# Window attention on eight cores: the reciprocals of the softmax totals move from VectorE to GpSimd, as a power of minus one

### What is the reference?

```python
def _gn(v, G=32, eps=1e-5):           # group norm over the image
    g = v.reshape(B_, H_, W_, G, C_ // G)
    m, s = mean(g), var(g)            # over axes 1, 2, 4
    return ((g - m) / jnp.sqrt(s + eps)).reshape(v.shape)

# x: (4, 256, 256, 192) float32; windows of 8x8, shifted by 4; 6 heads of 32
xw = windows(roll(_gn(x)))
xd = xw.reshape(b, nh, nw, 4, 2, 4, 2, c).max(axis=(4, 6))   # 16 keys a window
q, k, v = xq @ Wq + bq, xd @ Wk + bk, xd @ Wv + bv
attn = einsum('hbwpc,hbwqc->hbwpq', q * scale, k) + bias
attn = where(mask, -inf, attn)
probs = softmax(attn, axis=-1)                               # over 16 keys
out = einsum('hbwpq,hbwqc->hbwpc', probs, v) @ Wo + bo
return x + unroll(out)
```

### What does the change do?

GpSimd waits for the totals instead of for the reciprocals, raises them to the power of minus one itself (a tensor of minus ones, set up once, is the exponent), waits for its own result, and scales. VectorE's reciprocal goes, and its totals of the next block wait for GpSimd's power to have read the buffer.

```diff
-        total, inverse = (sb(n, [128, WH * HEADS]) for n in ("total", "inverse"))
+        total, inverse, minus_one = (sb(n, [128, WH * HEADS]) for n in ("total", "inverse", "minus_one"))
...
             done(nc.gpsimd.memset(power[:], -0.5))
+            done(nc.gpsimd.memset(minus_one[:], -1.0))
...
             def scale_probs(n):
-                pool.wait_ge(v_inv, n + 1)
+                pool.wait_ge(v_sum, n + 1)
+                nc.gpsimd.tensor_tensor(inverse[:], total[:], minus_one[:], ALU.pow).then_inc(g_inv, 1)
+                pool.wait_ge(g_inv, n + 1)
                 flat = scores[n % 2][:].rearrange("p g h n -> p (g h) n")
                 nc.gpsimd.tensor_tensor(flat, flat, inverse[:, :, None].to_broadcast([128, WH * HEADS, NK]),
                                         ALU.mult).then_inc(g_probs, 1)
...
             def totals(n):
                 dve.wait_ge(a_exp, n + 1)
                 if n:
-                    dve.wait_ge(v_inv, n)
+                    dve.wait_ge(g_inv, n)
                 nc.vector.tensor_reduce(total[:], scores[n % 2][:].rearrange("p g h n -> p (g h) n"), AX.X,
                                         ALU.add).then_inc(v_sum, 1)
-
-            def invert_totals(n):
-                dve.wait_ge(v_sum, n + 1)
-                if n:
-                    dve.wait_ge(g_probs, n)
-                nc.vector.reciprocal(inverse[:], total[:]).then_inc(v_inv, 1)
...
                 if inside(j):
                     totals(j)
-                    invert_totals(j)
```

More of the change, by code:

```diff
@@ L187, in attention_kernel @@
         p_mean, p_var, p_fold, g_rstd = (sem(n) for n in ("p_mean", "p_var", "p_fold", "g_rstd"))
-        g_z, g_keys, g_low, g_probs = (sem(n) for n in ("g_z", "g_keys", "g_low", "g_probs"))
+        g_z, g_keys, g_low, g_inv, g_probs = (sem(n) for n in ("g_z", "g_keys", "g_low", "g_inv", "g_probs"))
         a_keys, a_kv, a_fk, a_fv, a_exp, a_p = (sem(n) for n in ("a_keys", "a_kv", "a_fk", "a_fv", "a_exp", "a_p"))
         v_half, v_pool = sem("v_half"), sem("v_pool")
-        v_kv, v_fv, v_max, v_sum, v_inv, v_p, v_y = (
-            sem(n) for n in ("v_kv", "v_fv", "v_max", "v_sum", "v_inv", "v_p", "v_y"))
+        v_kv, v_fv, v_max, v_sum, v_p, v_y = (
+            sem(n) for n in ("v_kv", "v_fv", "v_max", "v_sum", "v_p", "v_y"))
         p_kv, p_fk, p_fv, p_s, p_sub, p_t, p_av = (
```

### What does the profiler show before the change?

One profiled execution on the slowest core, in us unless ns is written; L12 is line 12 of the kernel. 1 busy time (PEld: TensorE's weight loads), 2 busy tenths in 40 slices (PEclk: granted clock), 3 DMA queues, 4 the chain that ended last, 5 costly groups with the idle time before them and its releaser, 6 DMA issues.

```text
span 608.0 us, 22197 instructions; the slowest of 8 cores (599.2 to 608.0 us)
## 1 busy us (share of the span) xinstructions
PE 408.2 (67%) x10151; PEld 332.9 (55%) x7783; DVE 490.2 (81%) x867; ACT 286.1 (47%) x578; POOL 330.5 (54%) x618
## 2 busy tenths in 40 slices
PE   0001000000268999999989989899998899899984
PEld 0000000000146887788768868787887787688764
DVE  2688988899736898898969988888998888699873
ACT  0000000000035777667657767667776667577741
POOL 7000000000076788787858886777887778668820
PEclk9999999999978999999989999999999999899996
DMA  8999999999605799797868796999779889959754
GB/s 232 321 352 343 346 331 345 343 341 347 232 2 125 174 216 254 198 239 210 211 174 242 216 231 182 211 238 224 207 233 220 206 226 195 222 165 250 175 148 141
DMA packets 81866, 140.88 MB, mean 232 GB/s; under 512 B 9570, under 2 KB 58980, under 8 KB 75620
## 3 DMA queue, kind: packets, MB, share of 16 engines
q1 hardware_dynamic: 80640, 138.45, 81.9%
q10 hardware_dynamic: 1124, 1.01, 0.7%
HBM read 76.50 MB, written 25.17 MB: 167 GB/s over the span
## 4 chain that ended last, share of the span: by engine, by line
PE 60%; issue 5%; DVE 2%; SPq 2%; POOL 1%; ACT 1%; DMA 1%; POOLq 0%; ACTq 0%; DVEq 0%
PE ps L638 46%; PE ps L647 9%; PE ps L758 4%; SPq L226 1%; DMA vw<-folded_v 1%; DVE folded_v L509 1%; DVE x_buf L538 1%; POOL pooled_b L306 1%; ACT folded_k L596 0%; DVE pl L532 0%; ACT kv L589 0%; SPq L217 0%; ACT folded_v L604 0%; DVE total L521 0%; POOL pooled_a L306 0%
## 5 line engine op out<-in xcount | busy, mean ns | idle before, releaser
L596 ACT ACTIVATE folded_k<-ps 128x1024 f32<-128x1024 f32 (+1 forms) x128 | 96.8, 808 | 91.2 <-PE ps L638 91.2
L478 DVE BATCH_NORM_STATS2 stats<-stat_x 128x6 f32<-128x512 f32 x192 | 116.8, 676 | 28.3 <-DMA stat_x<-stat_source 28.2
L582 ACT ACTIVATE kh_a<-pooled_a 128x128 f16<-128x128 f32 x64 | 19.9, 311 | 191.8 <-POOL pooled_b L306 191.5
L638 PE MATMUL ps<-ph,vw 96*128 96x64 f16 (+1 forms) x2048 | 94.3, 198 | 4.3 <-issue 2.6
L638 PEld LDWEIGHTS ps<-ph,vw 96*128 96x128 f16 (+1 forms) x2048 | 79.4, 106 | 26.7 <-issue 24.4
L509 DVE TENSOR_TENSOR folded_v<-ps,folded_v 128x768 f16<-128x768 f32 (+1 forms) x128 | 87.2, 723 | 2.6 <-ACT folded_v L604 2.5
L502 DVE SCALAR_TENSOR_TENSOR kv<-ps,kv 128x384 f16<-128x384 f32 x64 | 35.7, 558 | 62.4 <-ACT kv L589 62.4
L647 PE MATMUL ps<-pl,vw 96*128 96x64 f16 (+1 forms) x1024 | 84.3, 195 | 0.0
L350 POOL TENSOR_TENSOR rstd<-spread,power 128x2 f32<-128x2 f32 x1 | 0.7, 722 | 151.4 <-DVE spread L492 151.4
L604 ACT ACTIVATE folded_v<-ps 128x768 f16<-128x768 f32 (+1 forms) x128 | 76.3, 648 | 11.9 <-PE ps L638 4.9
L638 PE MATMUL ps<-part,same_group 128*128 128x1 f32 x2 | 0.6, 363 | 115.3 <-DVE part L441 115.3
(11 more groups left out here) (106 smaller groups left out, 1083.8 us busy)
## 6 DMA issues: line engine op xcount, KB each, us to landing
stat_x<-stat_source SPq DMA_DIRECT2D x48, 1024.0 KB, 21.5
vw<-folded_v SPq DMA_DIRECT2D x384, 96.0 KB, 3.7
x_buf<-x SPq DMA_DIRECT2D x64, 384.0 KB, 6.2
y<-x_buf SPq DMA_DIRECT2D x64, 384.0 KB, 4.3
wkv<-Wkv ACTq DMA_DIRECT2D x1, 384.0 KB, 13.1
wq<-Wqt ACTq DMA_DIRECT2D x1, 256.0 KB, 17.1
wo<-Wo ACTq DMA_DIRECT2D x1, 192.0 KB, 8.5
out_bias<-out_bias_hl ACTq DMA_DIRECT2D x8, 0.4 KB, 6.3
```

Of the source, the lines that this page charges most:

```text
L478: last = nc.vector.bn_stats(stats[span][:, at:at + 6], stat_x[k][:, BN * b:BN * b + BN])
L582: nc.scalar.activation(kh_a[k][:], pooled_a[k][:], ACT.Copy)
L596: last = nc.scalar.activation(to, given, ACT.Copy)
L638: return nc.tensor.matmul(o, left, right, start=start, stop=stop, skip_group_check=True)
```

### How fast was the old version?

| what | us |
|---|---|
| median of 3 runs (lowest, highest) | 608.66 (608.51, 612.22) |
| the profiled execution's own time | 609.73 |
| span of its slowest core | 608.0 (cores: 599.2 to 608.0) |
| busy in the span: TensorE matmul | 408.2 (67%) |
| busy: VectorE | 490.2 (81%) |
| busy: ScalarE | 286.1 (47%) |
| busy: GpSimd | 330.5 (54%) |

### What did the forecast say?

The prediction took GpSimd to set the pace instead of TensorE: a round of 5.38 + 1.5 (power) + 0.1 (wait) = 6.98 us, 0.58 us more in each of 64 steps, 37 us in all, so 646 us, range 606 to 740.

### Faster or slower?

The edit cost 30.1% of the run time.

The changed kernel took 792.96 us (median of 4 runs, 791.09 to 795.49) against 610.44 us for the kernel before (median of 4): a ratio of 1.3006, 95% interval 1.2935 to 1.3078. One of those four runs, of 620.93 us, was in a slower state of the chip, and every ratio in this document compares fast runs alone, so it need not equal the ratio of the two medians. Its profiled execution spans 793.6 us on the slowest core, and all eight cores lie between 785.8 and 793.6 us.

What follows compares the result with a forecast made beforehand.

Steps and rivals of the forecast that it cites:

- the size of the power: In GpSimd's round, before the scaling of the probabilities: the new power of 128x24 was taken to cost 1.5 us.
- the forecast's own upper end: GpSimd's power if all beyond its start is work by column: about 4.8 us for 24 columns, a step over 10 us.
- the forecast's sum: GpSimd's round of 5.38 + 1.5 + 0.1 = 6.98 us: 0.58 us more in each of 64 steps, 37 us in all.
- The mechanism: In each step GpSimd, with a round of 6.98 us, sets the pace instead of TensorE, whose step lasts about 6.4 us.
- VectorE's freed 0.30 us come back nowhere: The 0.30 us reciprocal taken from VectorE, which isn't the limit, was claimed to save no time.
- A gap of about 1 us absorbs a power of up to 1 us: GpSimd idles 1.05 us a step before the next pooled keys; a power under about 1 us was to cost nothing.
- The forecast's way to the other side: Power nearly all start, GpSimd under TensorE's pace, VectorE's freed time starts TensorE a little earlier: kernel ends at 607 us.

### Why was the prediction wrong?

The prediction said 646 us, between 606 and 740, and slower by over 1% with a chance of 0.70. The kernel took 792.96 us.

**The main cause.** GpSimd's power of 128x24 takes 4.17 us, and it is added to each of 64 rounds (GpSimd's work for one step) of an engine that idled for about 1 us in a round. The step grows from 6.43 us on average, the pace that TensorE set, to 9.34 us, and 63 times that difference is 183 us, the whole loss. With a multiplication of the same 128x24 in the power's place (its products aren't the reciprocals), and every wait of the change kept, the kernel took 610.38 us (ratio to the kernel before 0.9957, interval 0.9922 to 0.9992). With the power on 12 of the 24 columns it took 680.67 us.

**The step that failed: the size of the power.** The forecast took 1.5 us, from a single power of 128x2 that lasts 722 ns. It split that into a start of 0.35 us, which it took to be that of any operation, and 0.37 us that might be start or might be work by the column, and named both ends: 0.75 us and 4.8 us for 24 columns. Then it chose a value near the lower end without a row for it. The truth is near the upper end. The four lengths measured (medians) are 721 ns for 2 columns, 1011 for 4, 2272 for 12 and 4167 for 24: from 4 columns up a straight line of 158 ns a column on a start of 0.38 us. The plain start was smaller than estimated too: a multiplication of 24 columns took 234 ns and one of 384, the scaling, took 839 ns, which is 1.7 ns a column and a start of 0.19 us. So at 2 columns 2 x 158 = 316 of the 721 ns were work by the column, and that part grew twelvefold. The range stopped at 740 us although the forecast's own upper end, 4.8 us, gives 5.38 + 4.8 + 0.1 = 10.3 us a round and about 860 us. One length at a tiny size can't separate start from slope, and where the two ends lie a factor of six apart the range has to reach both.

**The rest of the sum.** With 4.17 in place of 1.5 us the forecast's sum would have been 646 + 64 x 2.67 = 817 us, 24 too many. About 15 of them: the rest of the round with the new wait is 5.25 us, not 5.38 + 0.1, because the low part of the keys takes 0.43 us in the changed kernel and took 0.64 us before. About 5: a round in the middle of the kernel takes 9.42 us, but all of them average 9.34 us. About 2: the steps before took 6.43 us on average, not 6.4. What is left is 2 us.

**The mechanism: right.** The forecast had GpSimd overtake TensorE as the engine that sets the pace. In the chain of work that ended last, followed back from the last instruction, TensorE held 60% of the span before, and GpSimd holds 68% after; GpSimd was busy for 56.76 of 60 us, and the 0.20 us that it still waited in a round were on its own result. A rival had the same size: the power lies between the totals and the transposes, and TensorE waited 132.9 us for the scaled probabilities between 220 and 760 us. With the reciprocals back on VectorE and an unused power of the same size behind the scaling, TensorE waited once for the probabilities and the kernel still took 806.78 us. That wait was a symptom of a full GpSimd.

**VectorE's freed 0.30 us come back nowhere: nearly right.** With the multiplication in the power's place they are freed too, and that kernel is 0.4% faster than the kernel before, with an interval that ends just below 1.

**A gap of about 1 us absorbs a power of up to 1 us: wrong in part.** The forecast's way to the other side leaned on it. The same kernel with the power on only 4 columns, 1.01 us, was slower than the kernel before (632.85 against 615.82 us, ratio 1.0303, interval 1.0241 to 1.0364): 0.27 us of each step were paid. GpSimd held 56% of the span in the chain that ended last and TensorE 5%, so GpSimd and not TensorE set the pace there. Its round averaged 6.70 us and not 6.28 us, the sum of its usual operations and 1.03 us of power: the powers averaged 1.09 us, a subtraction often took 0.62 us instead of 0.43 us, and in 26 rounds from 240 to 580 us GpSimd waited for VectorE's pooled keys. The multiplication, 0.23 us, was absorbed. The work in one round of the trace is therefore not a fixed length, and a gap as wide as the new operation isn't enough.

The Trainium skill, GPSIMD Engine Reference, section 4.1 (Engine selection), sends elementwise additions, multiplications and maxima on a tile to VectorE and calls GpSimd about 2x slower for operations with two inputs. For the reciprocals of this kernel the traces agree with the direction, but the distance is far larger: GpSimd's power took 4167 ns and VectorE's reciprocal, another operation with the same result, 303 ns, fourteenfold.

Open: a division of one by the totals in the power's place was planned and has no measured time, so whether GpSimd has a cheaper way to reciprocals isn't shown. Nor was there another arrangement of the totals that gives the power fewer columns.

### What carries over to other kernels?

Before a function like a power is moved to GpSimd, measure it at the size that it will have: its time goes with the columns (here 158 ns each, against 1.7 ns for a multiplication), and one row at two columns says next to nothing about 24. Then compare the round of the engine that receives it, averaged over many steps and not read from one, with the pace of the engine that sets it. A wait for the product, however long in the list of waits, doesn't tell whether the place or the load is to blame; put the same load where nobody waits for it, and see.

### What did the runs show of the hardware that was not expected?

**The power of 128x24 is steady and doesn't hang on these data.** All 64 powers of 128x24 in the changed kernel took 4163 to 4181 ns on real totals, and on a constant 5.3 they took 4162 to 4181 ns. None, so not the first either, took longer. (The short powers vary: on 4 columns from 1006 to 1387 ns.)

```profile
L346 POOL TENSOR_TENSOR inverse<-total,minus_one x64: 4163/4167/4181, 189.3 to 777.5; 128x24 f32<-128x24 f32 x64
```

```profile
L398 POOL TENSOR_TENSOR unused<-base,minus_one x64: 4162/4167/4181, 189.7 to 791.4; 128x24 f32<-128x24 f32 x64
```

**TensorE's granted clock fell with its idle time.** It was 0.972 to 0.977 over the spans of the cores before and 0.862 to 0.881 after, where TensorE was busy for 44.08 instead of 58.58 of 60 us and idled up to 3.7 us at a time in front of the transposes; the figures are means of stretches at 2.4 and at 1.2 GHz. With the power on 12 columns they were 0.958 to 0.986. No cost of it shows in the changed kernel: from 220 to 760 us the list of waits has GpSimd wait for nothing but its own results.

**GpSimd's own operations get longer beside VectorE's pooling of the keys.** Its groups from 220 us to the end of the steps (busy, mean ns of one), of the kernel before and then of the changed one:

```profile
L337 POOL TENSOR_TENSOR kl_a<-pooled_a,kh_a 128x128 f16<-128x128 f32 x55 | 37.8, 687 | 4.6 <-ACT k_b L583 0.4
```

```profile
L338 POOL TENSOR_TENSOR kl_a<-pooled_a,kh_a 128x128 f16<-128x128 f32 x57 | 24.5, 431 | 4.5
```

The same subtraction took 687 ns in one kernel and 431 in the other. The timelines say what it ran beside. In the kernel before one starts at 404.37 us and takes 0.64 us, while VectorE pools keys:

```profile
404.75 0.66 DVE L458 TENSOR_TENSOR pool_half<-x_buf 128x384 f32<-128x384 f32 x1
405.45 0.50 DVE L462 TENSOR_TENSOR pooled<-pool_half 128x192 f32<-128x192 f32 x1
```

In the changed kernel one starts at 402.44 us and takes 0.43 us; VectorE's pooling was over at 400.82 us. From 220 to 580 us of the kernel before, 38 of 55 such subtractions took 0.62 to 0.92 us, and each of them overlaps one of the two pooling instructions; the other 17 took 0.43 us, and none of them does. The same holds in all six profiled kernels, from 220 us to the last steps: each of the 260 GpSimd instructions that took over 0.06 us more than the shortest of their kind overlaps the pooling. VectorE pays too: its `pool_half` took 0.54 us at the least and up to 1.22 us with the power on 4 columns. An overlap doesn't always lengthen: in the changed kernel 56 of 58 powers of 128x24 overlap the pooling and none took over 4181 ns. No run moves the pooling alone, so what in the overlap costs the time isn't shown.
